# A new order of work in a gated attention's rounds and at the heads of three stages

### What does this kernel compute?

```python
x = x + L0_attn(layernorm(x))          # gated attention: 16 heads, 4 key/value groups
x = x + L0_xattn(layernorm(x), ctx)
x = x + L0_ffn(layernorm(x))           # experts
x = x + L1_attn(layernorm(x))          # self attention, 16 heads of 16, q and k RMS-normed
x = x + L1_xattn(layernorm(x), ctx)    # causal self part and context part
x = x + L1_ffn(layernorm(x))

# the gated attention
qkv = silu(conv4(concat(x @ Wq, x @ Wk, x @ Wv)))      # causal, 4 taps
g = -exp(A_log) * softplus(x @ Wa + dt_bias)
alpha, beta = sigmoid(x @ Walpha), sigmoid(x @ Wb)
def step(carry, inp):                                  # over time
    d = exp(gt)
    Hkk = d * Hkk + outer(kt, kt)
    Hkv = d * Hkv + outer(kt, vt)
    xq = qt
    for _ in range(2):
        xq = qt - 0.25 * xq @ Hkk
    ot = xq @ Hkv
o = rms_norm(o * alpha) * norm_w
return o @ Wo
```

### Which lines change?

It has four parts. (1) x comes in four transfers, one for each batch, and the norm's statistics wait for each in turn; the 128 x 128 constants are made in the gated attention's own program, and the larger selectors (`pick`, `unpick`) only when all of x is turned. (2) The small products are done batch by batch between the turns, and the split of the gate sums goes behind the first round's convolution on GpSimd. (3) In the rounds the projection's parts come in the order 2, 3, 1, 0 with the output's transposes ahead of the last part; the Silu table is loaded by hand ahead of the convolutions; the convolution of part 0 goes ahead of the addition to x; the products for `Ed` go between the two halves of the decay masks; and in each pass the second rescaling of X goes behind the first mask product of the next pass. (4) In the self and cross attention's heads VectorE takes over batch 0's squares and splits (in the cross attention only the first piece), batch 1's preparation goes behind them, and GpSimd clears the keys' spare rows after the splits or the values' rows.

```diff
-            sp.dma_start(k.x[:], x_in.rearrange("b (t p) d -> p (b t) d", p=P)).then_inc(loaded, 16)
-            sp.wait_ge(loaded, 16)
+            for b in range(B):
+                sp.dma_start(k.x[:, b * TT:(b + 1) * TT, :], x_in[b].rearrange("(t p) d -> p t d", p=P))\
+                  .then_inc(k.loaded[b], 16)
...
+                select_constants(pool, k)
+                pool.wait_ge(ln.s_xT, B)
                 for tile in (pick, unpick):
                     pool.memset(tile[:], 0.0).then_inc(s_pick, 1)
...
                 pool.tensor_copy(halves[:], pick[:, :, 0:HK]).then_inc(s_pick, 1)
+                convolve(0)
                 pool.wait_ge(s_Gc, 2)
...
-                convolve(0)
...
                     pe.wait_ge(s_Gn, n + 1)
-                    pe.wait_ge(s_x, n + PRIMED)
-                    for c in range(TT):
-                        for i in range(2):
-                            mm = pe.matmul(
-                                Eps[:, c, i, :],
...
-                    mm.then_inc(s_E, 1)
                     pe.wait_ge(s_conv, n * 3 + 3 + PRIMED)
                     pe.wait_ge(s_first, n * (KW + 1) + KW + 1)
                     for cc in range(2):
+                        if cc == 1:
+                            pe.wait_ge(s_x, n + PRIMED)
+                            for c in range(TT):
...
+                            mm.then_inc(s_E, 1)
...
+                pe.wait_ge(k.made, 5)
+                ln.turn(pe, 0)
+                for b in range(1, B):
                     ln.turn(pe, b)
...
+                    small_products(b - 1)
+                small_products(B - 1)
                 pe.wait_ge(s_smallc, 1)
-                project(0, 0)
+                project(0, 0, (2, 3, 1, 0))
...
                         attend(n)
-                        project(n + 1, b)
+                        project(n + 1, b, (2, 3, 1))
+                        turn(n)
+                        project(n + 1, b, (0,))
                         out(n)
...
                         for cc in range(2):
+                            if r and cc:
+                                dve.wait_ge(s_X, n * 4 + 2 * r)
+                                dve.tensor_tensor(Xs[:, 2:4], X1[:, 2:4], Ed[:, 2:4], ALU.mult).then_inc(s_Xs, 1)
                             dve.wait_ge(s_W, n * 6 + 2 * r + cc + 1)
...
-                            dve.wait_ge(s_X, n * 4 + 2 * r + cc + 1)
-                            lo = max(1, 2 * cc)
-                            dve.tensor_tensor(Xs[:, lo:2 * cc + 2], X1[:, lo:2 * cc + 2], Ed[:, lo:2 * cc + 2],
-                                              ALU.mult).then_inc(s_Xs, 1)
+                            if cc == 0:
+                                dve.wait_ge(s_X, n * 4 + 2 * r + 1)
+                                dve.tensor_tensor(Xs[:, 1], X1[:, 1], Ed[:, 1], ALU.mult).then_inc(s_Xs, 1)
...
                             convolve(n + 1, lag, 1)
+                        for lag in range(1, KW):
+                            convolve(n + 1, lag, 2)
                     dve.wait_ge(s_out, n + 1)
                     xb = k.x[:, bass.ds(b * TT, TT), :].rearrange("p t n -> p (t n)")
                     dve.tensor_tensor(xb, bank[:, 6:8, :].rearrange("p a n -> p (a n)"), xb,
                                       ALU.add).then_inc(s_x, 1)
-                    if following:
-                        for lag in range(1, KW):
-                            convolve(n + 1, lag, 2)
...
                 def following(n):
+                    act.preload_act_table_set(SILU)
                     act.wait_ge(s_silu, n * 4)
-                    first(n)
+                    first(n, 1)
+                    later(n, 1)
...
                         turned(n)
-                        later(n + 1, 2)
-                        later(n + 1, 3)
+                        convolve(n + 1)
                         silus(n + 1)
...
         elif kind == "sums":
+            if n == 0:
+                self.squared(dve, at, 0)
...
+            if n == 0:
+                self.normed_parts(dve, 0)
+        elif kind == "split":
+            self.split(dve, at, n, u)
...
-        head = (prep.first(0) + prep.values(0) + [("sums", 0, 0)] + prep.first(1) + prep.normed(0) + prep.values(1)
-                + [("sums", 1, 0)])
+        normed = prep.normed(0)
+        head = (prep.first(0) + [("sums", 0, 0)] + prep.values(0) + normed[:2] + [("split", 0, 0)] + normed[2:]
+                + [("split", 0, 1)] + prep.first(1) + prep.values(1) + [("sums", 1, 0)])
...
-        head = [("norm", 0, 0), ("scale", 0, 0)] + prep.turns(0) + prep.first_half(0) + prep.values(0) + prep.second_half(0)
+        head = ([("norm", 0, 0), ("scale", 0, 0)] + prep.turns(0) + prep.first_half(0) + [("split", 0, 0)]
+                + prep.values(0) + prep.second_half(0))
...
-                own.clear(pool)
-                con.clear(pool)
-                for b in range(B):
-                    prep.pool(pool, at, b)
+                own.clear_values(pool)
+                own.clear_keys(pool)
+                con.clear_values(pool)
+                prep.split(pool, at, 0, 0, 1)
+                pool.wait_ge(prep.s_split, 4)
+                con.clear_keys(pool)
+                for piece in range(2):
+                    prep.split(pool, at, 0, 1, piece)
```

More of the change, by code:

```diff
@@ L32 @@
 EXP_LN = "natural_log_exp_and_others"
+SILU = "silu_and_others"
 NEG = -1e30
@@ L123, in constants @@
     k.one = sb("one", [P, 1])
-    loaded, filled, made = sem("loaded"), sem("filled"), sem("made")
+    filled, k.made = sem("filled"), sem("made")
+    k.loaded = [sem(f"loaded{b}") for b in range(B)]
     with nc.Block() as block:
@@ L136, in _, with select_constants @@
             pool.wait_ge(filled, 9)
[L137 to L146, removed]
+def select_constants(pool, k):
+    for tile in (k.ident, k.identb):
+        pool.affine_select(out=tile[:], in_=tile[:], compare_op=ALU.not_equal, fill=1.0, base=0,
+                           pattern=[[-1, P]], channel_multiplier=1).then_inc(k.made, 1)
+    for tile, fill in ((k.mask_kq, NEG), (k.tri, 0.0)):
+        pool.affine_select(out=tile[:], in_=tile[:], compare_op=ALU.is_ge, fill=fill, base=0,
+                           pattern=[[1, P]], channel_multiplier=-1).then_inc(k.made, 1)
+    pool.affine_select(out=k.mask_qk[:], in_=k.mask_qk[:], compare_op=ALU.is_ge, fill=NEG, base=0,
+                       pattern=[[-1, P]], channel_multiplier=1).then_inc(k.made, 1)
 class Norm:
@@ L210, in __init__, with stats @@
             sem(f"ln_{x}") for x in ("bn", "mv", "log", "rstd", "xn", "turned", "xT"))
-    def stats(self, dve):
+    def stats(self, dve, arrived=None):
         for t in range(NT):
+            if arrived and t % TT == 0:
+                dve.wait_ge(arrived[t // TT], 16)
             dve.bn_stats(self.st[:, t, :], self.k.x[:, t, :]).then_inc(self.s_bn, 1)
@@ L223, in rstd, with scale @@
         act.activation(self.rstd_[:], self.lnv[:], ACT.Exp, scale=-0.5).then_inc(self.s_rstd, 1)
-    def scale(self, dve):
+    def scale(self, dve, b=None):
         dve.wait_ge(self.s_rstd, 1)
-        for t in range(NT):
+        for t in range(NT) if b is None else range(b * TT, (b + 1) * TT):
             dve.tensor_scalar(self.xn[:, t, :], self.k.x[:, t, :], self.mv[:, t, 0:1], self.rstd_[:, t:t + 1],
@@ L397, in _, with project @@
                 pe.wait_ge(s_nw, 48)
-                def project(n, b):
+                def project(n, b, parts):
                     pe.wait_ge(s_w, n * 16 + 16)
-                    for m in (2, 3, 0, 1):
+                    for m in parts:
                         M = P if m < 3 else HK
@@ L430, in attend @@
                     for cc in range(2):
+                        if cc == 1:
+                            pe.wait_ge(s_x, n + PRIMED)
+                            for c in range(TT):
+                                for i in range(2):
+                                    mm = pe.matmul(
+                                        Eps[:, c, i, :],
+                                        halves[:, c * G4 + 2 * i:c * G4 + 2 * i + 2, :].rearrange("p a f -> p (a f)"),
+                                        Gn[:], start=True, stop=True)
+                            mm.then_inc(s_E, 1)
                         for q in range(2):
@@ L494, in attend, with turn @@
                             mm.then_inc(s_Y if r < 2 else s_O, 1)
-                def out(n):
+                def turn(n):
                     pe.wait_ge(s_on, n + 1)
@@ L512, in out, with small_products @@
                     mm.then_inc(s_out, 1)
-                for b in range(B):
-                    ln.turn(pe, b)
[L516 to L521, removed]
+                def small_products(b):
+                    pe.wait_ge(ln.s_xT, b + 1)
+                    for t in range(b * TT, (b + 1) * TT):
+                        for h in range(KD):
+                            mm = pe.matmul(bank[:, t // 8, (t % 8) * SMALL:(t % 8 + 1) * SMALL],
```

(149 more changed lines are left out.)

61 lines of the change are left out of this document (25 added, 36 removed).

### What does the profiler show before the change?

One profiled execution on the slowest core, in us unless ns is written; L12 is line 12 of the kernel. 1 busy time (PEld: TensorE's weight loads), 2 busy tenths in 40 slices (PEclk: granted clock), 3 DMA queues, 4 the chain that ended last, 5 costly groups with the idle time before them and its releaser, 6 DMA issues. The chain is left out here.

```text
span 3039.0 us, 40736 instructions
## 1 busy us (share of the span) xinstructions
PE 2583.7 (85%) x14766; PEld 1465.2 (48%) x14766; DVE 1788.6 (59%) x3633; ACT 1322.3 (44%) x2615; POOL 571.1 (19%) x336
## 2 busy tenths in 40 slices
PE   4789889888689489995589985999999999999687
PEld 3455555555457378884233333334434434333246
DVE  4567766676444501113476753877777777878375
ACT  1343443344133022221055761467676676677530
POOL 2210111011000322221543208033024014000000
PEclk8899999999799589997689997899999999999889
DMA  1000000000110556553132205424223322420000
GB/s 44 14 19 10 19 19 16 13 20 10 52 33 12 211 161 195 181 180 88 55 84 64 83 12 131 97 75 92 58 59 70 96 59 49 96 43 1 30 0 28
DMA packets 133155, 195.91 MB, mean 64 GB/s; under 512 B 18044, under 2 KB 111880, under 8 KB 127112
## 3 DMA queue, kind: packets, MB, share of 16 engines
q1 hardware_dynamic: 124840, 183.60, 21.4%
q0 software_dynamic: 8160, 10.26, 2.0%
HBM read 138.30 MB, written 55.53 MB: 64 GB/s over the span
## 5 line engine op out<-in xcount | busy, mean ns | idle before, releaser
L1844 DVE TENSOR_REDUCE xa_at_part<-xa_bank 128x1 f32<-128x400 f32 (+5 forms) x1280 | 638.4, 551 | 208.8 <-PE xa_bank L1773 116.2
L1936 ACT ACTIVATE xa_at_pr<-xa_bank 128x512 f32<-128x512 f32 (+4 forms) x1088 | 535.1, 562 | 218.2 <-PE xa_bank L1793 146.6
L1773 PE MATMUL xa_bank<-xa_con_k,xa_con_q 96*128 96x400 bf16 (+1 forms) x1024 | 289.5, 344 | 6.6 <-DMA xa_con_k<-con_k_parts 3.8
L1793 PE MATMUL xa_bank<-xa_con_q,xa_con_k 99*128 99x512 bf16 (+1 forms) x832 | 259.7, 384 | 15.0 <-ACT xa_at_pr L1936 14.1
L1810 PE MATMUL xa_bank<-xa_at_pr,xa_con_V 128*17 128x512 f32 (+1 forms) x1664 | 223.4, 607 | 0.1
L1773 PEld LDWEIGHTS xa_bank<-xa_con_k,xa_con_q 96*128 96x128 bf16 x1024 | 95.9, 98 | 257.0 <-issue 151.1
L1504 ACT ACTIVATE ex_hT<-ex_bank,ex_b 128x256 f32<-128x256 f32 x184 | 87.1, 473 | 294.1 <-PE ex_bank L1354 294.1
L1844 DVE TENSOR_REDUCE sa_at_part<-sa_bank 128x1 f32<-128x512 f32 x256 | 160.4, 683 | 52.8 <-PE sa_bank L1773 52.8
L1354 PE MATMUL ex_bank<-ex_xsT,ex_W 128*128 128x256 f32 x736 | 164.2, 382 | 0.9 <-DVE ex_xsT L1448 0.9
L357 POOL TENSOR_TENSOR ga_cv<-ga_cv,ga_raw 128x511 f32<-128x511 f32 (+2 forms) x48 | 55.1, 1148 | 575.7 <-ACT ga_raw L747 573.0
L1366 PE MATMUL ex_bank<-ex_W,ex_hT 128*128 128x256 f32 x736 | 162.7, 379 | 0.0
(11 more groups left out here) (423 smaller groups left out, 4715.2 us busy)
## 6 DMA issues: line engine op xcount, KB each, us to landing
ex_W<-in_ex_w SPq DMA_DIRECT2D x46, 1024.0 KB, 7.1
con_k_parts<-xa_parts SPq DMA_DIRECT2D x24, 400.2 KB
xa_con_k<-con_k_parts SPq DMA_DIRECT2D x16, 600.4 KB, 8.1
ga_w<-in_ga_w SPq DMA_DIRECT2D x16, 448.0 KB
xa_con_k<-con_k_parts SPq DMA_DIRECT2D x16, 400.2 KB, 9.7
sa_q_parts<-sa_parts SPq DMA_DIRECT2D x48, 128.0 KB
sa_sa_q<-sa_q_parts SPq DMA_DIRECT2D x16, 384.0 KB, 3.8
own_q_parts<-xa_parts SPq DMA_DIRECT2D x48, 128.0 KB
```

What stands on the lines that cost most here:

```text
L1773: mm = pe.matmul(dst[:, 0:N], c.kind.q[c.u][0:Heads.ROWS, h, t * P:(t + 1) * P], c.kind.k[c.u][0:Heads.ROWS, h, at:at + N], start=True, st ...
L1793: mm = pe.matmul(dst[0:kn, 0:hi - lo], c.kind.k[c.u][0:Heads.FULL, 2 * pp + a, at:at + kn], c.kind.q[c.u][0:Heads.FULL, 2 * pp + a, lo:hi] ...
L1844: top = dve.reduce_max(self.part[i % 2][:, t, h, chunk:chunk + 1], self.side_bank(self.plan.index[unit])[:, 0:N], axis=AX)
L1936: act.activation(self.pr[0:kn, pair % self.PROBS, a, 0:hi - lo], self.bank[0:kn, one % self.SCORES, 0:hi - lo], ACT.Exp, scale=self.SCALE) ...
```

### What were the times without the change?

| | |
|---|---|
| Median of 3 runs | 3038.45 us (3037.21 to 3042.21) |
| Profiled execution | 3040.87 us, span 3039.0 us |
| Granted TensorE clock, mean | 0.925 of full speed |
| Busy: TensorE | 2583.7 us (85%) |
| Busy: VectorE | 1788.6 us (59%) |
| Busy: ScalarE | 1322.3 us (44%) |
| Busy: GpSimd | 571.1 us (19%) |

### What happened to the run time?

Run time went down by 2.9%.

The changed kernel takes 2949.64 us (median of 4 runs, 2949.55 to 2953.33), beside 3039.8 us of the kernel before: a ratio of 0.9706, 95% interval 0.969 to 0.9723, or 90 us less. The profiled execution took 2953.33 us, with a span of 2951.3 us.

What follows compares the result with a forecast made beforehand. The prediction took no engine as full in the gated attention, each waiting in turn along a chain. Savings of 50 + 17 + 6 + 10 = 83 us gave 2955 us, plus 5 allowed for moved waits: 2960 us, range 2925 to 2998.

Steps and rivals of the forecast that it cites:

- 50 us from the rounds: Gated attention's rounds: table load and taps 2.9 us, rescaling 0.4 us, so 15 x 3.3 = 50 us saved.
- 5 taken off: Whole kernel: an allowance of 5 us for waits that only move, raising the forecast from 2955 to 2960 us.
- the table load: Gated rounds: loading the activation table while the scalar engine waits for a projection takes up to 1.28 us from the chain.
- The taps: Gated rounds: the query half's last three convolution taps, put ahead of the addition to x, save up to 2.31 us.
- the second rescaling of X: Gated rounds: it no longer precedes the first mask product, counted as 0.4 us a round.
- The start, 17 us: Before the rounds: small products mixed with turning and earlier norm, 13 us; with GpSimd's convolution (3.73 us) off the chain, 17.
- Self attention, 6 us: Self attention's head: VectorE takes over batch 0's splits, ending its 18.07 us idle, but batch 1's preparation moves behind: 6 us.
- Cross attention, 10 us: Cross attention's head: GpSimd's context split begins when its data is there, not behind the other split, 10 us sooner.
- The other side: Gated rounds: decay products waiting for the later addition lose 2.31 us each round, no head gains: 3073 us; slower given 0.02.

### Why was the prediction right?

The prediction gave 2960 us (2925 to 2998) as the sum of 50 us from the rounds, 17 from the start, 6 and 10 from the two attention heads, and 5 taken off. The time is 2949.64 us. The direction and the four places of the gain were right; one mechanism (the table load) was wrong, and most sizes were off: the rounds gave more than was counted (65 to 68.5 us beside 50), the start less (9.6 beside 17). That the sum came within 10.4 us is in part luck.

The main cause is the new order in the gated attention's rounds: with the rounds alone put back to the old order the kernel takes 3014.35 us, 65 us of the 90; in the profiles a round went from 44.48 to 39.91 us. Within them the largest part is the place of the last three taps of the query part's convolution, VectorE's work of 2.31 us that the decay masks wait for. With only these put back behind the addition to x, the kernel takes 2991.82 us (executions from 2982.63 to 3021.88), 42 more at the median, and 2.7 us more a round.

- *"The activation's table load of 1.28 us stands between the convolutions and the next round's exponentials", so up to 1.28 us are saved a round.* This step fell. Without the early load the kernel takes 2949.99 us, with rounds of 39.92 us, the same. In the kernel before, ScalarE stood idle for another 1.55 us behind the load, until the taps were done; what ended last was the query part's Silu behind them. A row's place in time was taken for a place on the chain.
- *The taps save up to 2.31 us, less what the addition moves back; with the load, 2.9 us.* The mechanism of the taps was right, and the deduction of 0.7 for the addition was not needed. With the taps put back, the rounds at full clock take 2.34 us more, the whole length of the taps. Every second round takes 0.85 us more on top, since TensorE's granted clock then falls to 0.50 for 3.4 us behind its wait for the taps: that makes 2.7 on average, and the prediction did not have it. The addition hardly moves back, since it waits for the output products: it starts 12.08 us after the gated output, and with the taps behind it 11.88, VectorE standing idle 1.94 us ahead of it. So the taps fill an idle time, and the masks begin 12.5 us after the output instead of 15.5.
- *0.4 us a round from the second rescaling of X, which now stands behind a mask product.* Measured 0.50 a round: with it put back, the kernel takes 2956.67 us, 7 more.
- *The earlier turns of the outputs* were given nothing; put back behind the whole projection, a round takes 0.38 us more (2953.23 us). Some 0.9 us a round remain for the order of masks, `Ed` and Silus and for parts together, which were not tried alone.
- *The start, 17 us.* In the profiles it is 9.6. The small products were copied 14.5 us sooner, as counted, and the convolution (3.73 us) left GpSimd's chain. But GpSimd now builds the selectors, and runs the convolution, beside the gate chain (VectorE's work from these products to the gate sums), which takes 16.9 us instead of 8.0. With the selectors built beside the norm again, that chain takes 8.0 us, though the norm is held up more than that and the kernel takes 2954.5 us. The chain's longer wait has a second price: TensorE, idle for 6.42 us ahead of the gate sums' products, takes 6.40 us for them instead of 3.69. The prediction moved work on one engine and did not ask what would then run beside it. The 9.6 is itself one reading: in six kernels with this start the first gated output comes 9.6 to 14.9 us sooner than in the one trace of the kernel before.
- *Self attention, 6 us:* 6.8 in the profiles. VectorE's wait of 18.07 us ahead of batch 1's sums is 0.26; how much of the 6.8 this wait gives, no run separated.
- *Cross attention, 10 us:* 3.7, and up to 7.8 in the profiles of the other kernels with this head. The context's split began 14 us sooner, but VectorE's and GpSimd's splits now run side by side and slow each other: GpSimd's four instructions take 15.7 us instead of 12.2, VectorE's last two 4.29 and 4.65 us beside 1.76 for its first two. The norm's four scalings took 2.83 us instead of 7.03; GpSimd's clearing of the context keys' spare rows, which ran beside them, comes later now. The first of the scores' maxima came 56.4 us after the stage's norm began instead of 61.7. No run separated these.
- *The other side* (the decay products' wait for the addition sets the round's end, 3073 us) did not come about, for only the second half of the masks waits for the addition, and TensorE is still busy with the first (the `Ed` products start at 361.44 us, behind the last product of the first half at 361.21, with no wait between; the addition had ended at 360.92).

### What carries over to other kernels?

Before an instruction's length is counted as saved, look at what its follower waits for last: here a 1.28 us load between two steps was free, and 2.3 us of taps were not. Work that needs nothing from a wait belongs ahead of that wait in its engine's list: VectorE stood at the output product with taps ready to run. And when GpSimd's work is moved, the price is read from what VectorE does at the new place, in rows of both.

### What did the runs show of the hardware?

GpSimd held VectorE up for whole instructions, and only some of VectorE's. Beside the selects, an addition of two SBUF tiles took 1.76 us instead of 0.43 and ended 0.3 us behind the select (39.35 + 2.00 = 41.35, 39.88 + 1.76 = 41.64), and the norm's scaling took 15.27 us instead of 2.67 for eight; the reciprocal, with one input, took 2.15 us in both kernels. The Trainium skill, page "SBUF — State Buffer", section "Who interferes with whom", states that a VectorE instruction with two SBUF inputs contends with a GpSimd instruction that reads SBUF, and that scalings in their two-port mode do too, the loser being blocked for the whole instruction; the trace agrees for the addition and the reciprocal, with the numbers above, and the scalings are held up as it states, though no run here shows which mode they ran in.

The granted clock added a little to what the order of work gave. In the kernel before the rounds ran at a mean of 0.98, in the changed kernel at 1.00, in these two lines of the stretch view (window and its length; busy us of TensorE, its weight loads, VectorE, ScalarE and GpSimd; granted clock; DMA share; GB/s; first the kernel before, then the changed one). In time this is about 4 of the 68.5 us: 15 rounds of 44.20 us, which most rounds of the kernel before took, would make 663.0 us, and they took 667.2.

```profile
118.00:785.00 667.00, 587.22 (x3659) 370.24 (x3658) 468.11 (x796) 257.71 (x525) 70.68 (x75) 0.98 0.06 16
```

```profile
108.00:707.00 599.00, 568.21 (x3660) 362.55 (x3659) 465.73 (x796) 256.97 (x525) 70.72 (x75) 1.00 0.06 17
```

With the taps put back, TensorE idled 2.90 us at the seam, and in every second round its matmuls then took 0.63 us instead of 0.39, started 0.42 us apart instead of 0.22, at a granted clock of 0.50: the lower of its two levels (1.2 instead of 2.4 GHz). In the changed kernel TensorE goes from the output products to the turns and the masks without a wait at this place, and the rounds all take 39.8 to 39.9 us. At the start the changed kernel lost by it: behind an idle time of 6.42 us the 96 gate sum products took 6.40 us at a granted clock of 0.56, beside 3.69 at 1.00 where nothing had to be waited for.

The start also differs from one execution to the next. In the changed kernel with the old rescaling of X, whose start is the same program, a group of 16 small products took 1.98 us where the changed kernel's took 3.47, they were copied at 31.00 us instead of 39.09, and the first gated output came at 102.8 us instead of 108.1. What decides it, no run shows.

```profile
21.97 1.98 PE L526 MATMUL ga_bank<-ga_wsm,ga_xT 128*128 128x36 f32 x16
...
31.00 0.76 DVE L601 COPY ga_small<-ga_bank 128x576 f32<-128x576 f32 x1 [2.27 <-PE ga_bank L526]
```
